# A recurrence kept in one buffer, value sums on four column groups, scores by halves, and another prologue order

### What does this kernel compute?

```python
def step(s, rkvw):                     # the recurrence, s is (b, 32 heads, 16, 16)
    r_t, k_t, v_t, w_t = rkvw
    a = k_t[:, :, :, None] * v_t[:, :, None, :]
    out = jnp.einsum('bhk,bhkd->bhd', r_t, u * a + s)
    return (a + w_t[:, :, :, None] * s, out)
_, outs = jax.lax.scan(step, s0, xs)
...
scores = jnp.einsum('bkgld,bksd->bkgls', q, k) * scale    # attention
scores = scores + encoder_attention_mask[:, :, None, :, :]
attn = jax.nn.softmax(scores, axis=-1)
out = jnp.einsum('bkgls,bksd->bkgld', attn, v)
```

### Which lines change?

Four parts. (1) S is gone: v is kept with a zero column in front, so that AB arrives shifted by one column, and product, scan and the multiplication by r all work in AB, of which there are four buffers instead of three (three loads ahead); a buffer is freed when TensorE has reduced it. The first state is written to column 0 of AB once its load has landed. (2) The value sums of four units are issued together, once in four ticks, on four column groups of TensorE, instead of two units once in two ticks; PT has five buffers instead of three. The second copy of OT to SBUF is gone, and VectorE divides straight from PSUM. (3) The scores of a unit signal and wait by halves. (4) In the prologue the first four recurrences stand between the pieces, and the pieces have an order of their own.

```diff
-NAB = 3
+NAB = 4
-NPT = 3
-NS = 3
+NPT = 5
+FIRST_PIECES = ["spK", "pV", "spW", "pK", "spR", "dw1", "dw2", "pRa", "pRb", "spG", "pGa", "pGb", "gta", "gtb"]
-        vT = sb("vT", [P, C, T])
+        vT = sb("vT", [P, C, T + 1])
 # SyncE, unit_in: when a load may start
-                        sp.wait_ge(sem["scan"], n - NAB + 1)
+                        sp.wait_ge(sem["red"], n - NAB + 1)
 # following: what is loaded at unit u
-                b, u = (b, u + NAB) if u + NAB < UNITS else (b + 1, u + NAB - UNITS)
+                b, u = (b, u + NAB - 1) if u + NAB - 1 < UNITS else (b + 1, u + NAB - 1 - UNITS)
 # GpSimd, product
-                ab = AB[:, n % NAB, :, :]
-                gp.tensor_tensor(ab, ab, kT[b % 2][:, c:c + 1, :].to_broadcast([P, DH, T]),
+                ab = AB[:, n % NAB, :, 1:T]
+                gp.tensor_tensor(ab, ab, kT[b % 2][:, c:c + 1, 0:T - 1].to_broadcast([P, DH, T - 1]),
 # GpSimd, prologue
-            for i in range(STEPS):
-                for name in PIECES[i]:
-                    piece(0, name)
+            for name in FIRST_PIECES[0:FIRST_PIECES.index("pRa")]:
+                piece(0, name)
+            product(0, 0)
+            product(0, 1)
+            piece(0, "spG")
             norm_in(1)
-            for u in range(NAB - 1):
-                product(0, u)
 # ScalarE, initial
-                if n - NS + 1 > 0:
-                    act.wait_ge(sem["red"], n - NS + 1)
-                sc.copy(S[:, n % NS, :, 0], s0[:, b % 2, c, q * DH:q * DH + DH]).then_inc(sem["begin"], 1)
+                act.wait_ge(sem[f"vb{n % NAB}_in"], 16 * (n // NAB + 1))
+                sc.copy(AB[:, n % NAB, :, 0], s0[:, b % 2, c, q * DH:q * DH + DH]).then_inc(sem["begin"], 1)
 # ScalarE, exps
-                if 0 <= j - 3 < AUNITS and (j - 3) % 4 == 3:
-                    ...
-                    sc.copy(OT[:], ps[:, 5, :]).then_inc(sem["ot2"], 1)
                 if j < AUNITS:
-                    act.wait_ge(sem["neg"], count("neg", a, j + 1))
                     for h in range(GRP):
+                        if h == 0:
+                            act.wait_ge(sem["neg_low"], count("neg_low", a, j + 1))
+                        if h == GRP // 2:
+                            act.wait_ge(sem["neg"], count("neg", a, j + 1))
 # ScalarE, tail
                 if n is not None:
                     initial(n, 1)
-                    initial(n, 2)
...
+                if n is not None:
+                    initial(n, 2)
                 act.wait_ge(sem["k_ps"], count("k_ps", b, 1))
 # VectorE, recurrence and times_r
-                dve.wait_ge(sem["begin"], n + 1)
                 dve.wait_ge(sem["kv"], n + 1)
...
-                    ins = vv.tensor_tensor_scan(S[:, n % NS, k, 1:T], wT[b % 2][:, c, 0:T - 1], AB[:, n % NAB, k, 0:T - 1],
+                    state = AB[:, n % NAB, k, 1:T]
+                    ins = vv.tensor_tensor_scan(state, wT[b % 2][:, c, 0:T - 1], state,
...
+                dve.wait_ge(sem["begin"], n + 1)
                 dve.wait_ge(sem["scan"], n + 1)
-                state = S[:, n % NS, :, :]
+                state = AB[:, n % NAB, :, :]
 # VectorE, largest
-                    dve.wait_ge(sem["sc_ps"], count("sc_ps", a, j + 1))
...
+                        if h == 0:
+                            if past("sc_ps", a, 2 * j + 1):
+                                dve.wait_ge(sem["sc_ps"], count("sc_ps", a, 2 * j + 1))
+                        if h == GRP // 2:
+                            ins.then_inc(sem["neg_low"], 1)
+                            if past("sc_ps", a, 2 * j + 2):
+                                dve.wait_ge(sem["sc_ps"], count("sc_ps", a, 2 * j + 2))
...
-                    dve.wait_ge(sem["ot2"], count("ot2", a, n + 1))
+                    dve.wait_ge(sem["ot_ps"], count("ot_ps", a, n + 1))
...
-                    o = OT[:].rearrange("p (h g e) -> p h g e", h=GRP, g=4)
+                    o = ps[:, 5, :].rearrange("p (h g e) -> p h g e", h=GRP, g=4)
 # VectorE, prologue
-            for i in range(STEPS):
-                for name in PIECES[i]:
-                    piece(0, name)
+            for name in FIRST_PIECES[0:FIRST_PIECES.index("pRa")]:
+                piece(0, name)
             centre_state(0)
+            recurrence(0, 0)
+            piece(0, "spG")
+            times_r(0, 0)
             norm_in(1)
+            recurrence(0, 1)
+            times_r(0, 1)
+            piece(0, "gta")
+            piece(0, "gtb")
+            recurrence(0, 2)
             mix_in(1)
-            for u in range(K0):
-                recurrence(0, u)
-                times_r(0, u)
+            times_r(0, 2)
+            recurrence(0, 3)
             piece(1, "spV")
+            times_r(0, 3)
 # TensorE, scores
-                if past("neg", a, j):
-                    pe.wait_ge(sem["neg"], count("neg", a, j))
                 for h in range(2):
-                    ins = mm(tm["A"][:, h, :], Q4[:, 2 * kv + h, qt * P:(qt + 1) * P],
-                             K4[:, kv, :, :].rearrange("p a t -> p (a t)"), start=True, stop=True)
-                ins.then_inc(sem["sc_ps"], 1)
+                    if h == 0:
+                        if past("neg_low", a, j):
+                            pe.wait_ge(sem["neg_low"], count("neg_low", a, j))
+                    else:
+                        if past("neg", a, j):
+                            pe.wait_ge(sem["neg"], count("neg", a, j))
+                    mm(tm["A"][:, h, :], Q4[:, 2 * kv + h, qt * P:(qt + 1) * P],
+                       K4[:, kv, :, :].rearrange("p a t -> p (a t)"), start=True, stop=True).then_inc(sem["sc_ps"], 1)
 # TensorE, sums
-                if 2 <= j < AUNITS + 2 and j % 2:
+                if 4 <= j < AUNITS + 2 and j % 4 == 1:
...
-                        for u in (j - 3, j - 2):
+                        for u in range(j - 5, j - 1):
```

More of the change, by code:

```diff
@@ L65 @@
     x_in=16, xr_in=16, prev_in=16, s0_in=16, ctx_in=16, mask_in=16, k_out=16, k4_in=128, v_out=16 * DH,
-    vb0_in=16, vb1_in=16, vb2_in=16, q_hi_out=16, q_lo_out=16, q4_in=128, y_out=16,
+    vb0_in=16, vb1_in=16, vb2_in=16, vb3_in=16, q_hi_out=16, q_lo_out=16, q4_in=128, y_out=16,
     w0_in=16, w1_in=16, w2_in=16, w3_in=16,
@@ L72 @@
     k_ps=1, v_ps=1, k_hi=1, k_lo=1, v_aug=1,
-    sc_ps=AUNITS, neg=AUNITS, pr=AUNITS, pt_ps=AUNITS, pt=AUNITS, pv=AUNITS, ot=SETS, ot_ps=SETS, ot2=SETS, at=SETS,
+    sc_ps=2 * AUNITS, neg_low=AUNITS, neg=AUNITS, pr=AUNITS, pt_ps=AUNITS, pt=AUNITS, pv=AUNITS, ot=SETS, ot_ps=SETS, at=SETS,
     oT_ps=1, oT=1, wo1_ps=1, res_b=1, y1=1, var3=1, rstd3=1, y_done=1,
@@ L128, in build @@
         AB = sb("AB", [P, NAB, DH, T])
-        S = sb("S", [P, NS, DH, T])
         PT = [sb(f"PT{i}", [P, 4, T]) for i in range(NPT)]
@@ L276, in values_out @@
                     sp.dma_start(vscr[n % 2, :, :, j, :].rearrange("q h t -> h q t"),
-                                 vT[j * H:(j + 1) * H, :, :]).then_inc(sem["v_out"], 16)
+                                 vT[j * H:(j + 1) * H, :, 0:T]).then_inc(sem["v_out"], 16)
             def context_in(b, n):
@@ L304, in keys_in @@
                 sp.wait_ge(sem["k_out"], count("k_out", b, 16))
-                if past("sc_ps", b - 1, AUNITS):
-                    sp.wait_ge(sem["sc_ps"], count("sc_ps", b - 1, AUNITS))
+                if past("sc_ps", b - 1, 2 * AUNITS):
+                    sp.wait_ge(sem["sc_ps"], count("sc_ps", b - 1, 2 * AUNITS))
                 if b == 0:
@@ L360, in _ @@
             values_out(0)
-            for u in range(NAB):
+            for u in range(NAB - 1):
                 unit_in(0, u)
@@ L435, in _ @@
             const(gp.memset(th[:], 0.0))
+            const(gp.memset(vT[:, :, 0:1], 0.0))
             pool.wait_ge(s_cst, n[0])
@@ L471, in product @@
                     pool.wait_ge(sem["proj"], count("proj", b, PROJ["pK"]))
-                ab = AB[:, n % NAB, :, :]
-                gp.tensor_tensor(ab, ab, kT[b % 2][:, c:c + 1, :].to_broadcast([P, DH, T]),
+                ab = AB[:, n % NAB, :, 1:T]
+                gp.tensor_tensor(ab, ab, kT[b % 2][:, c:c + 1, 0:T - 1].to_broadcast([P, DH, T - 1]),
                                  ALU.mult).then_inc(sem["kv"], 1)
             def ahead(b, u):
-                b, u = (b, u + NAB - 1) if u + NAB - 1 < UNITS else (b + 1, u + NAB - 1 - UNITS)
+                b, u = (b, u + 2) if u + 2 < UNITS else (b + 1, u + 2 - UNITS)
                 if b < B:
@@ L576, in piece @@
                         act.wait_ge(sem["v_out"], count("v_out", n - 1, 16 * DH))
-                    sc.copy(vT[:], fm["A"]).then_inc(sem["proj"], 1)
+                    if n == 0:
+                        act.wait_ge(s_const, 1)
+                    sc.copy(vT[:, :, 1:T + 1], fm["A"]).then_inc(sem["proj"], 1)
                 if name == "pK":
@@ L619, in exps @@
             def exps(a, j):
-                if 0 <= j - 3 < AUNITS and (j - 3) % 4 == 3:
-                    if past("ot_ps", a, (j - 3) // 4 + 1):
```

(50 more changed lines are left out.)

### What does the profiler show before the change?

One profiled execution on the slowest core, in us unless ns is written; L12 is line 12 of the kernel. 1 busy time (PEld: TensorE's weight loads), 2 busy tenths in 40 slices (PEclk: granted clock), 3 DMA queues, 4 the chain that ended last, 5 costly groups with the idle time before them and its releaser, 6 DMA issues.

```text
span 1717.9 us, 17785 instructions
## 1 busy us (share of the span) xinstructions
PE 1323.9 (77%) x6144; PEld 835.2 (49%) x6144; DVE 1198.0 (70%) x2409; ACT 599.1 (35%) x1230; POOL 463.6 (27%) x230
## 2 busy tenths in 40 slices
PE   5746669687987789688987889788977885679375
PEld 4525446454564456455565456455554553335242
DVE  3196975677877877767877868777777875784242
ACT  1101022264214632355215531355215531463073
POOL 2143422322233322322223322322223321220000
PEclk8968689899998899889998899799988998689688
DMA  7433465824884276824884376724883277424500
GB/s 259 106 85 98 119 141 155 168 75 99 187 174 129 63 149 182 171 74 99 188 175 128 73 154 171 167 74 110 187 176 119 70 172 160 109 56 105 86 0 13
DMA packets 80953, 215.98 MB, mean 126 GB/s; under 512 B 8544, under 2 KB 47840, under 8 KB 70368
## 3 DMA queue, kind: packets, MB, share of 16 engines
q1 hardware_dynamic: 80864, 214.84, 52.3%
HBM read 194.90 MB, written 19.92 MB: 125 GB/s over the span
## 4 chain that ended last, share of the span: by engine, by line
PE 50%; issue 19%; DVE 13%; ACT 7%; DMA 5%; POOL 4%; SPq 1%; DVEq 0%; POOLq 0%; ACTq 0%
PE ps L1082 13%; PE ps L1089 12%; PE ps L1263 6%; DVE S L850 5%; PE ps L1236 5%; DMA AB<-v_scratch 4%; PE ps L1208 3%; DVE SM L894 3%; PE ps L1124 3%; ACT PT L639 2%; PE ps L1222 2%; POOL X L464 2%; ACT SM L628 2%; POOL AB L473 1%; PE ps L1094 1%
## 5 line engine op out<-in xcount | busy, mean ns | idle before, releaser
L473 POOL TENSOR_TENSOR AB<-AB,kT 128x1024 f32<-128x1024 f32 x128 | 311.1, 2433 | 605.9 <-DVE S L861 346.3
L850 DVE TENSOR_TENSOR_SCAN S<-wT,s,AB 128x255 f32<-128x255 f32 x512 | 438.4, 917 | 1.5 <-ACT S L611 1.5
L894 DVE CUSTOM_DVE_ANT_0 SM<-ps,mask_t 128x256 f32<-128x256 f32 x512 | 185.3, 417 | 170.7 <-PE ps L1222 170.6
L628 ACT ACTIVATE SM<-SM,nmax 128x256 f32<-128x256 f32 x512 | 218.5, 499 | 176.1 <-DVE nmax L894 176.0
L1082 PE MATMUL ps<-X,ring 128*128 128x256 f32 x1024 | 259.3, 414 | 22.9 <-POOL X L464 22.9
L1236 PE MATMUL ps<-ident,SM 128*128 128x128 f32 x1024 | 158.5, 305 | 130.6 <-ACT PT L639 113.3
L1082 PEld LDWEIGHTS ps<-X,ring 128*128 128x128 f32 x1024 | 209.3, 208 | 76.9 <-POOL X L464 29.9
L1236 PEld LDWEIGHTS ps<-ident,SM 128*128 128x128 f32 x1024 | 129.8, 157 | 180.9 <-issue 115.6
L1089 PE MATMUL ps<-ring,SM 128*128 128x512 f32 x384 | 174.4, 605 | 14.8 <-DVE SM L970 13.6
L1208 PE MATMUL ps<-S,pick 128*32 128x256 f32 x1024 | 130.2, 441 | 63.1 <-DVE S L861 32.4
L1222 PE MATMUL ps<-K,Q 128*128 128x512 f32 x256 | 109.8, 516 | 86.0 <-issue 57.8
(11 more groups left out here) (118 smaller groups left out, 1350.5 us busy)
## 6 DMA issues: line engine op xcount, KB each, us to landing
AB<-v_scratch SPq DMA_DIRECT2D x128, 512.0 KB
Q<-q_scratch SPq DMA_DIRECT2D x64, 256.0 KB, 13.6
x_in_t<-in_x SPq DMA_DIRECT2D x16, 512.0 KB, 16.0
ring<-in_WkT SPq DMA_DIRECT2D x8, 1024.0 KB, 10.8
ring<-in_WrT SPq DMA_DIRECT2D x8, 1024.0 KB, 11.4
ring<-in_WgT SPq DMA_DIRECT2D x8, 1024.0 KB, 7.5
ring<-in_WoT SPq DMA_DIRECT2D x8, 1024.0 KB, 19.1
ring<-in_fWkT SPq DMA_DIRECT2D x8, 1024.0 KB, 5.3
```

The source lines that it names most:

```text
L473: gp.tensor_tensor(ab, ab, kT[b % 2][:, c:c + 1, :].to_broadcast([P, DH, T]), ALU.mult).then_inc(sem["kv"], 1)
L628: ins = sc.activation(SM[:, (j + 1) % 2, h, :], SM[:, (j + 1) % 2, h, :], ACT.Exp, scale=-1.0, bias=nmax[:, j % 2, h:h + 1])
L850: ins = vv.tensor_tensor_scan(S[:, n % NS, k, 1:T], wT[b % 2][:, c, 0:T - 1], AB[:, n % NAB, k, 0:T - 1], s0[:, b % 2, c, q * DH + k:q * D ...
L894: ins = vv.tensor_tensor_reduce(out=SM[:, (j + 1) % 2, h, :], in0=sps, in1=mask[:, j // KVH, :], scale=-1.0, scalar=3.0e38, op0=ALU.add, o ...
```

### How fast was the old version?

| what | before |
|---|---|
| median of 3 runs | 1714.32 us (1708.52 to 1730.59) |
| profiled execution: its own time / its span | 1719.66 us / 1717.9 us |
| TensorE busy (matmul) | 1323.9 us, 77% |
| VectorE busy | 1198.0 us, 70% |
| ScalarE busy | 599.1 us, 35% |
| GpSimd busy | 463.6 us, 27% |
| mean granted TensorE clock | 0.887 of full speed |
| share of the chain that ended last | PE 50%, issue 19%, DVE 13%, ACT 7%, DMA 5%, POOL 4% |

### What did the forecast say?

TensorE and VectorE together bound the kernel away from both ends, so a microsecond saved on either is worth about half. Terms 18 + 20 + 12 + 15 gave about 65 us; forecast 1652 us, range 1612 to 1695.

### Did it help?

Run time went down by 6.1%.

| what | before | after |
|---|---|---|
| median | 1716.5 us (1708.5 to 1730.6, 4 runs) | 1613.8 us (1609.1 to 1618.2, 4 runs) |
| ratio after / before | | 0.9389, 95% interval 0.9347 to 0.9431 |
| profiled execution: its own time / its span | 1719.7 / 1717.9 us | 1609.1 / 1607.3 us |
| TensorE, VectorE busy | 1323.9, 1198.0 us | 1245.0, 1204.4 us |
| mean granted TensorE clock | 0.887 | 0.901 |

The kernel is 6.1% faster, about 103 us. The ratio applied to the 1714.32 us from which the forecast was made gives 1609.6 us.

The account below looks back on a forecast made before the run.

Parts of the forecast that it names:

- Direction and most of the mechanism: Whole kernel: chance 0.77 of being faster, 0.18 of staying within 2%, 0.05 of being slower.
- Dropping 32 copies of OT frees ScalarE only, a few us: Second copy of OT: dropping its 32 copies frees only ScalarE, a few us, not counted in the sum.
- Sums on four column groups: Value sums on TensorE: about 110 us instead of 149.0; 25 to 39 us of TensorE time go, 18 counted.
- the share of 0.68: Today's paired sums: 0.29 us per record against 0.43 for full-width products of the same length.
- Scores by halves: Row maxima start one half earlier, next scores follow the first pair: 20 us in the loops, 12 at the end.
- Prologue: Before the first recurrence, gate, second norm and mix from 77 to 104 us: weaving recurrences in saves 15 us.
- In place, nothing: Recurrence buffers: scan and GpSimd's product keep their length, four buffers keep loads as early as before; no gain.
- The slower outcome: Clumped sums and later buffer release delay a load or score every step: near 1755 us; chance of slower 0.05.

### Why was the prediction right and wrong?

The measured change is the sum of four parts, priced by putting them back on the chip: the second copy of OT dropped, with the division read from PSUM, 35 us; the order of the prologue 26 us; the scores by halves 23 us; the value sums on four column groups 16 us (these two with the copy back as well). That is 100 of the 103 us, each part uncertain by 7 to 10. No one part makes the result; the largest is the one that the forecast gave a few us and left out of its sum. Its row stood in the answer on groups of instructions for the kernel before (busy us, mean ns | idle time before it, and what ended it):

```profile
L624 ACT COPY OT<-ps 128x512 f32<-128x512 f32 x32 | 18.8, 586 | 88.0 <-PE ps L1243 88.0
```

- **Direction and most of the mechanism: right.** Faster by over 2% was given 0.77, and scores, sums and prologue all pay. The forecast of 1652 us (1612 to 1695) counted 65 us (which would be 1649) where 103 came; the ratio puts the time at 1609.6 us, just under the range.
- **"Dropping 32 copies of OT frees ScalarE only, a few us": the step that failed.** It looked at how busy the engine was (35%) and not at what stood in front of the copy and behind it in its list. The row above has 88.0 us of waiting in front of 18.8 us of copies. With the copy alone put back the kernel took 1648.9 us, 35 more. ScalarE waited up to 4.7 us for TensorE's turned OT, with ready exponentials behind it, and TensorE's wait for the PT copy rose from 71 to 111 us. With the copy moved behind the exponentials that wait was gone and 10 of the 35 us with it. Another 11 of the remaining 25 us came from the move itself: six divisions of 2.25 us from SBUF behind a product of GpSimd, where the division from PSUM takes 0.42. So the wait is shown as a cause, worth 10 us and perhaps 21; the rest of the 35 us is not explained (the mean granted clock was lower in both runs, 0.892 and 0.885 against 0.901).
- **Sums on four column groups, 25 to 39 us of TensorE's time, 18 us: the size came, by a wrong working.** It took the 0.43 us of a full-width score record as the price of a serial record, but scores leave one record for a product and full fp32 products two, so the share of 0.68 meant nothing; and the reduction's own rows give a share of 0.59 (1.02 us for 8 records of half of 0.43 us each, 1.72 in all), not 0.5. The sums halved, 149 to 73 us, where the working had 110. But of that only 29 to 39 us came off TensorE's busy time, because the rest had run beside other products or went to a lower clock (0.911 to 0.892 and 0.899 to 0.886 with the new sums). Put back in their old place the sums cost 15 to 16 us, about half a microsecond for each of TensorE's, as the forecast had priced it. That both figures came out is in part luck: neither the overlap nor the clock was in the working, and no run separates them.
- **Scores by halves, 20 + 12 us: right mechanism, a little large.** With whole scores the kernel took 28 us more, 23 to 24 with the copy of OT in place. After the last loop the whole scores cost 4 us, not 12; most of the 18 us that this stretch won came from other parts (8.5 us with the copy put back).
- **Prologue, 15 us: right mechanism, undersized.** With the old order alone the kernel took 1639.6 us, 26 more. The forecast counted the stretch from 77 us on and took the second unit's scans at 103.95 us for the first. The first started at 98.5 us, and in the changed kernel it starts at 49.3 us, ahead of the gate projection.
- **In place, nothing: right.** With the other loop parts undone a loop took 121.7 us against 121.15, and the 1687.6 us plus 26 for the prologue give 1713, within 5 us of before.
- **The slower outcome (loads or scores late in every step): did not come.**

### What carries over to other kernels?

A small operation on an idle engine is not free if it waits for another engine in the midst of an in-order list: read the wait in front of it (88 us in front of 18.8 us of copies) and what is ready behind it, not the engine's busy share. Price a concurrency gain from records of the same data type, and then ask how much of it ran beside other work and what the clock will be afterwards: 76 us less of sums were worth 16 us. When parts undone singly cost more in sum than together, look first whether one of the undo edits brings a cost of its own (a wait put inside the sums cost 55 us, a moved copy 11 us of slow divisions); four runs in a table of two by two show whether the parts add.

### What did the runs show of the hardware?

**A column group does not wait for products of other groups that stand ahead of it in the list.** With the value sums of two units listed first and those of the other two behind them, records started at 510.43, 510.43, 510.45 and 510.46 us, the third and fourth from products four places behind. A round of four took 0.43 us at full clock, as long as a round of two in the run with a wait between the pairs. The Trainium skill, page "TensorEngine Tiling (Array Packing)", section Key Properties, says that tiles can load weights and multiply in parallel; the trace agrees (149.0 to 73.2 us).

**A division or scan of VectorE with both inputs in SBUF stands still while GpSimd multiplies.** The division of OT, 0.42 us as a rule, took 2.44 us before when GpSimd's product had just begun. VectorE, then GpSimd, in the kernel before:

```profile
959.00 2.44 DVE L908 TENSOR_TENSOR at_t<-OT,rc 128x256 f32<-128x256 f32 x1
961.36 0.74 DVE L850 TENSOR_TENSOR_SCAN S<-wT,s,AB 128x255 f32<-128x255 f32 x1
```

```profile
958.80 2.36 POOL L473 TENSOR_TENSOR AB<-AB,kT 128x1024 f32<-128x1024 f32 x1
```

Read from PSUM it took 0.42 us under the same product, in the kernel after:

```profile
1111.32 0.42 DVE L920 TENSOR_TENSOR at_t<-ps,rc 128x256 f32<-128x256 f32 x1
```

```profile
1111.20 2.36 POOL L473 TENSOR_TENSOR AB<-AB,kT 128x1020 f32<-128x1020 f32 x1 [3.88 <-DVE AB L867]
```

All 32 divisions from PSUM took 424 or 425 ns, 8 of them wholly and 6 partly under such a product. The Trainium skill, page "SBUF — State Buffer", section "SBUF: two separate sides", states an exclusive lock on a port pair that the two engines share, taken by a VectorE operation with two SBUF inputs against a GpSimd operation that reads SBUF; the trace agrees: the division at 959.0 us ended 0.28 us after the product (961.44 and 961.16 us), and so did the other eight in the kernel before that met one. The scan, which reads SBUF only, pays it too: 0.73 us where nothing of GpSimd overlapped (436 of 512 before), 1.85 us on average in the 16 that lay wholly under GpSimd's work. After the change more scans were caught (80 longer than 1 us, 57 before), and their sum rose from 438.4 to 461.8 us, which took back 23 us of VectorE time.
